# A two-batch decoder layer on eight cores: norms in two steps on ScalarE, attention by bank halves, context products in the first bank

### Which function is being tuned?

```python
# x, ctx: (16, 128, 256) f32; 16 heads of 16; mask: (16, 128)
x = layernorm(x + self_attention(layernorm(x) * g + b))   # causal, Wq Wk Wv Wo with biases
xn = rmsnorm(x) * norm_w
a = softmax(mask(xn @ wq.T, ctx @ wk.T) / 4) @ (ctx @ wv.T)
x = layernorm(x + sigmoid(xn @ wg.T) * (a @ wo.T))
combine = top-2 of softmax(x @ gate_w.T) over 8 experts, renormalised
h = gelu(x @ wd + bd) * combine                           # 8 experts of 64
x = layernorm(x + h @ wu + combine @ bu + gelu(x @ ws_d.T + bs_d) @ ws_u.T + bs_u)
```

### Which lines change?

The step after each statistic is split: ScalarE makes mean minus y while GpSimd makes the power, then scales; signs are undone in the turned copies (g and others negated). The maxima, masks and attended products are issued by halves of two banks, and output weights are permuted on the host to match. Context keys and values are made in GA, not GB. GpSimd multiplies norm_w into the query and gate weights once. The bias rows are three partitions wide, split on VectorE in two steps of 328 columns; the residual products become ScalarE copies. The Gelu runs in two halves and the shared part. The choice of the two experts uses match_replace. The orders of all engines are changed.

```diff
+            load(wq[:, 0], wq_in[:, 0], wq_ld[0])
+            load(wk[:, :, :], wk_in, wk_ld)
+            load(wq[:, 1], wq_in[:, 1], wq_ld[1])
+            sp.wait_ge(rowfill_ok, 1)
+            for h_ in range(PARTS):
+                load(rowt[h_:P:32, :], rows_in, rows_ld)
+            load(wv[:, :, :], wv_in, wv_ld)
+            load(c_t[:, :, :, :], ctx_in, kv_ld)
+            load(wb[:, 2:4], wb_in[:, 2:4], kv_ld)
...
+            def scale_weights():
+                pool.wait_ge(wqg_ld, 16)
+                pool.wait_ge(nwf_ok, 1)
+                gp.tensor_tensor(wb[:, 0:2], wb[:, 0:2], nwf[:, :].unsqueeze(1).unsqueeze(3).to_broadcast([P, 2, KC, D]),
+                                 ALU.mult).then_inc(scaled_ok, 1)
...
+            scale_weights()
...
+            def scaled(dst, src, factor):
+                return ac.activation(dst[:, :], src, ACT.Copy, scale=factor)
+
+            def below_mean(dst, src, mean):
+                return ac.activation(dst[:, :], src, ACT.Identity, scale=-1.0, bias=mean)
+
+            def centre_x(b):
+                act.wait_ge(x_ld[b], 16)
+                act.wait_ge(mv_ok[b], OF_X)
+                below_mean(xc[b], x_in[b][:, :], mv_x[b][:, 0:1]).then_inc(xn_ok[b], 1)
...
+            def norm_x(b):
+                act.wait_ge(xn_ok[b], 1)
+                act.wait_ge(rs_ok[b], OF_X)
+                scaled(xn[b], xc[b][:, :], rs_x[b][:, :]).then_inc(xn_ok[b], 1)
...
+            def keys_b(b):
+                act.wait_ge(kv_mm[b], 1)
+                ac.activation(flat(k_b[b][:, :, :]), GA[b][:, 0:HALF], ACT.Copy).then_inc(kb_sb[b], 1)
...
+            def residual_a(b):
+                act.wait_ge(vb_sb[b], 1)
+                ac.activation(GA[b][:, HALF:HALF + D], x_in[b][:, :], ACT.Copy).then_inc(vb_sb[b], 1)
...
+            def centre_a(b):
+                act.wait_ge(mv_ok[b], OF_A)
+                below_mean(yc[b], GA[b][:, HALF:HALF + D], mv_a[b][:, 0:1]).then_inc(ya_ok[b], 1)
+
+            def rms_a(b):
+                act.wait_ge(ya_ok[b], 1)
+                act.wait_ge(rs_ok[b], OF_R)
+                scaled(xr[b], yc[b][:, :], rs_r[b][:, :]).then_inc(ya_ok[b], 1)
+
+            def norm_a(b):
+                act.wait_ge(rs_ok[b], OF_A)
+                scaled(x1[b], yc[b][:, :], rs_a[b][:, :]).then_inc(ya_ok[b], 1)
+
+            def turned_xr(b):
+                act.wait_ge(turned_mm[b], 2)
+                scaled(flat(t2[b][:, :, :]), GB[b][:, 0:HALF], -1.0).then_inc(t2_sb[b], 1)
...
+            def inner(b, half):
+                act.wait_ge(h_mm[b][half], 1)
+                src = (GA[b], bank(2 * b))[half][:, 0:INNER // 2]
+                ac.activation(h[b][:, half * INNER // 2:(half + 1) * INNER // 2], src, ACT.Gelu).then_inc(h_ok[b][half], 1)
...
+            def residual_c(b):
+                act.wait_ge(h_ok[b][0], 1)
+                act.wait_ge(x2_ok[b], 2)
+                scaled(GA[b][:, 0:D], x2[b][:, :], -1.0).then_inc(h_ok[b][0], 1)
...
+            act.wait_ge(rowfill_ok, 1)
+            ac.activation(warm[:, :], neg_half[:, :], ACT.Exp)
+            act.wait_ge(vec_ld, 16)
+            centre_x(0)
+            norm_x(0)
+            centre_x(1)
+            norm_x(1)
             normed_a(0)
+            normed_a(1)
+            spread_heads()
             keys_a(0)
-            normed_a(1)
+            keys_a(1)
             values_a(0)
             turned_maxima(0, 0)
-            keys_a(1)
             weights(0, 0, 0)
             weights(0, 0, 1)
+            values_b(0)
             turned_maxima(0, 1)
-            keys_values_b(0)
+            keys_b(0)
+            residual_a(0)
             values_a(1)
             weights(0, 1, 0)
             weights(0, 1, 1)
-            gate_b(0)
+            centre_a(0)
+            rms_a(0)
+            turned_xr(0)
+            keys_b(1)
+            values_b(1)
+            residual_a(1)
             turned_maxima(1, 0)
-            keys_values_b(1)
+            centre_a(1)
+            rms_a(1)
+            turned_xr(1)
             weights(1, 0, 0)
             weights(1, 0, 1)
+            gate_b(0)
+            norm_a(0)
             turned_maxima(1, 1)
-            gate_b(1)
             weights(1, 1, 0)
             weights(1, 1, 1)
+            gate_b(1)
+            norm_a(1)
+            centre_b(0)
+            norm_b(0)
+            turned_x2(0)
             ac.activation(warm[:, :], neg_half[:, :], ACT.Gelu)
-            turned_x2(0)
+            centre_b(1)
+            inner(0, 0)
             router_tanh(0)
-            inner(0)
+            norm_b(1)
+            residual_c(0)
+            inner_shared(0)
             turned_x2(1)
+            inner(0, 1)
             router_tanh(1)
-            inner_turned(0)
-            inner(1)
-            inner_turned(1)
+            inner_shared(1)
+            inner_turned(0, 0)
+            inner(1, 0)
+            residual_c(1)
+            inner(1, 1)
+            inner_turned(1, 0)
+            inner_turned(0, 1)
+            inner_turned(1, 1)
+            centre_c(0)
+            norm_c(0)
+            centre_c(1)
+            norm_c(1)
...
+            def split_rows():
+                dve.wait_ge(rows_ld, 16 * PARTS)
+                v.scalar_tensor_tensor(out=rowu[:, :], in0=high(rowt[:, :]), scalar=below[:, :], in1=rowt[:, :], op0=ALU.mult,
+                                       op1=ALU.subtract)
+                dve.drain()
+                v.scalar_tensor_tensor(out=rowv[:, :], in0=high(rowu[:, :]), scalar=head_of[:, 2:3], in1=rowu[:, :], op0=ALU.mult,
+                                       op1=ALU.subtract).then_inc(part_ok, 1)
...
-                for a in range(2):
-                    v.tensor_tensor(tn[b][:, :, a, :], ut[b][:, a, :, 0, :],
-                                    rec[b][:, a, :].unsqueeze(2).to_broadcast([P, KC * 4, DH]), ALU.mult)
+                v.tensor_tensor(tn[b][:, :, :, :].rearrange("p n a d -> p a n d"), ut[b][:, :, :, 0, :],
+                                rec[b][:, :, :].unsqueeze(3).to_broadcast([P, 2, NJ * 4, DH]), ALU.mult)
...
+            def choice(b):
+                v.match_replace(left[b][:, :], top8[b][:, :], lg[b][:, :], -FAR)
+                dve.drain()
+                v.tensor_scalar(chosen[b][:, :], left[b][:, 0:NE], -FAR, 0.5, ALU.is_equal, ALU.mult)
...
             statistics_x(0)
             statistics_x(1)
-            norm_x(0)
+            negate_g()
             normed_a(0)
-            norm_x(1)
-            queries_a(0)
             normed_a(1)
+            queries_a(0, 0)
+            split_rows()
+            queries_a(0, 1)
+            maxima(0, 0, 1)
             maxima(0, 0, 0)
-            maxima(0, 0, 1)
+            queries_a(1, 0)
             masks()
-            queries_a(1)
-            attended(0, 0)
+            queries_a(1, 1)
             maxima(0, 1, 0)
             maxima(0, 1, 1)
+            attended(0, 0)
             statistics_a(0)
-            norm_a(0)
-            normed_b(0)
+            attended(0, 1)
             queries_b(0, 0)
             queries_b(0, 1)
-            attended(0, 1)
+            maxima(1, 0, 1)
             maxima(1, 0, 0)
-            maxima(1, 0, 1)
             statistics_a(1)
-            norm_a(1)
-            normed_b(1)
             queries_b(1, 0)
             queries_b(1, 1)
             maxima(1, 1, 0)
             maxima(1, 1, 1)
             attended(1, 0)
             add_b(0)
-            norm_b(0)
             attended(1, 1)
+            add_b(1)
             logits(0)
-            router_choice(0)
-            add_b(1)
+            choice(0)
             router_weights(0)
-            norm_b(1)
             weighted(0, 0)
+            logits(1)
             weighted(0, 1)
-            logits(1)
-            router_choice(1)
+            choice(1)
             router_weights(1)
             weighted(1, 0)
             weighted(1, 1)
-            inner_turned(0)
-            inner_turned(1)
             statistics_c(0)
-            norm_c(0)
+            mean_c(0)
             statistics_c(1)
-            norm_c(1)
+            mean_c(1)
...
+            def causal_half(pattern, j):
+                for s in range(2):
+                    for jq in range(NR):
+                        i = (jq + 2 * s) % NR
+                        g, o = slice(32 * i, 32 * i + 32), slice(32 * jq, 32 * jq + 32)
+                        off = OFF + 32 * (i - jq)
+                        mm(S[o, 2 * j + s, :, :, :].rearrange("p c a k -> p (c a) k"), identb[g, g],
+                           pattern[g, off:off + P].unsqueeze(1).to_broadcast([32, 4, P]), start=True, stop=False,
+                           skip_group_check=True)
...
+            def attend(n, b, j):
+                pe.wait_ge(e_ok[b][j], n + 1)
                 if n == 0:
                     pe.wait_ge(va_sb[b], 1)
-                    pe.wait_ge(weight_ok[b], 1)
+                    pe.wait_ge(ones_ok[b], 1)
+                else:
```

(191 more changed lines are left out.)

459 lines of the change are left out of this document (226 added, 233 removed).

### Where does the old version spend its time?

How to read it: one execution, slowest core, us unless ns; L and a number is a source line. 1 busy time by engine, 2 the same in 40 slices (tenths; PEclk the granted TensorE clock), 3 DMA queues, 4 the chain that set the end, 5 groups by cost and what they waited for, 6 DMA issues and landing times.

```text
span 68.1 us, 1492 instructions; the slowest of 8 cores (66.9 to 68.1 us)
## 1 busy us (share of the span) xinstructions
PE 55.1 (81%) x586; PEld 37.7 (55%) x586; DVE 43.4 (64%) x135; ACT 20.8 (31%) x39; POOL 13.0 (19%) x28
## 2 busy tenths in 40 slices
PE   3997889999889699998958976726999699999500
PEld 1332849775676468795645754405753076678300
DVE  4971988970289784599664995558775145564630
ACT  0192240069000476020592036942100322520000
POOL 5787993000000240000500000030003000001130
PEclk9999999999999999999999999997555799999997
DMA  0877999998000000000000000000000000000022
GB/s 0 203 178 193 327 250 361 324 320 305 16 0 10 0 0 0 10 0 0 0 0 0 0 0 10 0 0 0 0 0 0 0 0 0 0 0 0 5 72 77
DMA packets 2317, 4.53 MB, mean 66 GB/s; under 512 B 516, under 2 KB 1028, under 8 KB 2312
## 3 DMA queue, kind: packets, MB, share of 16 engines
q1 hardware_dynamic: 2016, 4.40, 21.3%
q10 hardware_dynamic: 296, 0.06, 0.4%
HBM read 4.19 MB, written 0.26 MB: 65 GB/s over the span
## 4 chain that ended last, share of the span: by engine, by line
PE 53%; DVE 26%; issue 6%; ACT 5%; DVEq 3%; POOL 2%; POOLq 1%; ACTq 0%
PE G L552 15%; DVE nm L354 10%; PE S L560 7%; PE G L546 6%; PE G L675 3%; PE S L650 3%; ACT e L257 3%; PE G L714 3%; DVE ut L359 2%; DVE o_t L367 2%; PE G L556 2%; PE G L760 2%; PE S L755 1%; DVE q_a L346 1%; PE G L773 1%
## 5 line engine op out<-in xcount | busy, mean ns | idle before, releaser
L354 DVE TENSOR_REDUCE nm<-S 128x8 bf16<-128x1024 f32 x8 | 9.3, 1208 | 0.9 <-PE S L631 0.6
L552 PE MATMUL G<-wdn,t 128*128 128x72 f32 (+1 forms) x16 | 7.1, 581 | 0.0
L560 PE MATMUL S<-ones_bf 128*128 128x512 bf16 x12 | 5.1, 615 | 1.1 <-DVE ones_bf L468 1.1
L359 DVE STREAM_TRANSPOSE ut<-G 128x512 f32<-128x512 f32 x4 | 2.8, 712 | 3.9 <-PE G L675 3.9
L179 POOL TENSOR_TENSOR rs_r<-mv_r,neg_half 128x1 f32<-128x1 f32 x2 | 1.1, 548 | 21.2 <-DVE mv_a L374 21.2
L253 ACT ACTIVATE nmt<-G 128x128 bf16<-128x128 bf16 x4 | 1.1, 277 | 12.7 <-PE G L638 12.7
L552 PEld LDWEIGHTS G<-wdn,t 128*128 128x128 f32 x16 | 3.5, 260 | 1.9 <-issue 1.8
L546 PE MATMUL G<-t,wa 128*128 128x128 f32 x32 | 4.1, 281 | 0.6 <-ACT t L229 0.6
L257 ACT ACTIVATE e<-S,key_bias 128x1024 f32<-128x1024 f32 x4 | 4.2, 1112 | 1.1 <-PE S L661 1.1
L179 POOL TENSOR_TENSOR rs_b<-mv_b,neg_half 128x1 f32<-128x1 f32 x2 | 1.1, 547 | 17.3 <-DVE mv_b L323 17.3
L546 PEld LDWEIGHTS G<-t,wa 128*128 128x128 f32 x32 | 3.7, 191 | 1.0 <-ACT t L229 0.9
(11 more groups left out here) (141 smaller groups left out, 114.7 us busy)
## 6 DMA issues: line engine op xcount, KB each, us to landing
wb<-in_wb SPq DMA_DIRECT2D x2, 512.0 KB, 8.1
wa<-in_wa SPq DMA_DIRECT2D x3, 256.0 KB, 4.9
wup<-in_wup SPq DMA_DIRECT2D x1, 640.0 KB, 10.9
wdn<-in_wdn SPq DMA_DIRECT2D x1, 584.0 KB, 9.8
x_in<-in_x SPq DMA_DIRECT2D x2, 128.0 KB, 2.3
c_t<-in_ctx SPq DMA_DIRECT2D x1, 256.0 KB, 5.8
wo_a<-in_wo_a SPq DMA_DIRECT2D x1, 256.0 KB, 7.9
wb<-in_wb SPq DMA_DIRECT2D x1, 256.0 KB, 8.8
```

Of the source, the lines that this page charges most:

```text
L354: v.tensor_reduce(nm[b][:, 2 * j:2 * j + 2, 0:HP], S[:, 2 * j:2 * j + 2, :, :, :].rearrange("p r c a k -> p r (c a) k"), op=ALU.max, axis= ...
L359: v.transpose(ut[b][:, :, :, :, :].rearrange("p a n s d -> p (a n s d)"), GB[b]).then_inc(u_rd[b], 1)
L552: last = mm(dst, src[:, k, :], w[:, k, :], start=start and k == 0, stop=(k == KC - 1), skip_group_check=True)
L560: mm(bank(r).rearrange("p (n k) -> p n k", k=P), ones_bf[:, :], ones_bf[:, :].unsqueeze(1).to_broadcast([P, 4, P]), start=True, stop=True)
```

### How long did it take before?

| quantity | before |
|---|---|
| device time, median of 3 (lowest to highest) | 70.43 us (70.11 to 70.75) |
| profiled execution, slowest core (1), span of its instructions | 68.1 us |
| spans of all cores | 66.9 to 68.1 us |
| mean granted TensorE clock, core 0 / core 1 (spans 67.1 / 68.1 us) | 0.975 / 0.943 |
| granted clock of core 1, 0 to 42 us / 42 to 54 / 54 to 62 | 1.00 / 0.72 / 1.00 |
| TensorE busy in 16 to 25 / 25 to 34 / 34 to 42 / 42 to 54 us | 7.69 / 8.65 / 5.92 / 9.48 us |
| row maxima, VectorE, 128x8 of 128x1024 | 8 of 1208 ns |
| norm step after self attention, VectorE, from PSUM | 4 of 544 ns |
| weighting of turned xr, VectorE | 2 of 424 ns |
| power -0.5 on GpSimd | 547 ns each |
| copy PSUM to SBUF 128x256, ScalarE | about 390 ns |
| table load, ScalarE | 2 of 1283 ns |
| row splitting on GpSimd | 2 of 2012 ns |
| output product after context attention, batch 0, at 42.06 us | 1.12 us |
| transposes of x against the identity as residual, self attention, in the chain | 0.43 us |

### What happened to the run time?

The edit saved 3.3% of the run time.

The changed kernel takes 68.16 us (67.91 to 68.35, 4 runs) against 70.59 (70.11 to 70.97, 4 runs): a ratio of 0.9665, 95% interval 0.9609 to 0.9722, or 2.43 us less.

The account below looks back on a forecast made before the run. The prediction took one dependent chain per batch, two interleaved on in-order engines, as the bound, TensorE having 53% of the chain that ended last. 1.0 + 1.3 + 1.7 = 4.0 us off 70.43 gave 66.4 us, range 64.5 to 68.7.

Parts of the forecast that it names:

- the sum of 4.0 us: Whole kernel: start 1.0, middle 1.3 and end 1.7 us won, off 70.43 us.
- The end, 1.7 us in the sum: Expert stage: seven fillers and the split Gelu keep TensorE busier, last residual products leave it; 1.7 us won.
- at similar latency, so each link stays about as long: Middle: ScalarE takes VectorE's two norms after attention (0.54 us each) and weighting of t (0.42 us), links not growing.
- The middle, 1.3 us: Attention, both batches: shorter VectorE queue, context products off the waiting bank, residual product (0.43 us per batch) off TensorE; 1.3 us.
- The start, 1.0 us: Up to the first normed x: fewer warm-ups, norm on ScalarE in two steps, batch 1's 2.09 us norm ended; 1.0 us.
- three fewer warm-up matmuls: Start: twelve warm-ups held TensorE until 6.16 us with x ready at 4.85; nine save 3 x 0.43 us.
- The way to a slower kernel: Overloaded in-order ScalarE, fillers at low clock ahead of the turn: 71.5 us; chance of over 1% slower 0.05.

### Why was the prediction right, and which steps missed?

The forecast was 66.4 us, range 64.5 to 68.7, faster; 68.16 was measured. The direction and the range held, the sum of 4.0 us was too large: 2.43 came. The gain came from the end of the kernel, more than was forecast there, while the start gave almost nothing; so part of the fit of the total is two misses that offset each other.

**The main cause.** The expert stage, from the turn of the first x2 (the normed output of the context attention, transposed by TensorE) to the last output statistics, fell from 17.06 to 14.66 us (medians over the cores); before that turn the changed kernel is no earlier (46.6 against 46.0 us). Two things made it. First, TensorE's clock: before, TensorE idled 1.3 us ahead of that turn and then ran at 1.2 GHz for several us, with a granted clock of 0.81 over the stage on the slowest core; five filler matmuls (products that nobody reads) put there alone, in the kernel before, gave 1.00 and 15.88 us on all cores, and 69.72 us for 70.67 (the interval of that ratio just includes 1). Taken out of the changed kernel (with the two later ones), the fillers left it at 73.62 us or more, slower than before the change, and its stage at a median of 17.03 us: without a held clock the rearrangement gains nothing there. Second, at full clock both times, the other 1.22 us. TensorE's idle time in the stage fell from 1.91 us to 0.76, and its work stayed the same, 13.97 and 13.91 us without fillers, although two residual products left it; putting those back cost 0.84 us of stage and gave 69.31 us. What took their place is in part the down products, now split: with their bias rows those of batch 1 take 2.55 us of the chain that ended last, against 1.95 before. That, and which of the new orders closed the idle time, is read from the traces and was not run apart.

**The end, 1.7 us in the sum.** Right in mechanism, too small in size for the stage: it measured 2.40 us. The forecast capped it because cores with a mean clock of 0.975 ended only 1 us earlier; but those had a low stretch too (a clock of 0.90 over the stage), so they were no sample of a full clock. Less a new wait of 0.94 us ahead of the stage, 1.46 us was left.

**That new wait was not in the sum.** The forecast had it that ScalarE takes the norms "at similar latency, so each link stays about as long". From the first z (the gated output of the context attention) to the turn of x2 it takes 3.76 us against 2.82. The first step of the norm stands 0.87 us behind batch 1's gate and norm in ScalarE's order, and ScalarE's two steps from SBUF take 0.51 us each, not the estimated 0.4. With the norm put ahead of them it took 3.08 us, so 0.68 of the 0.94 us is ScalarE's queue and 0.26 the link in two steps; but the stage behind it grew by 0.56: most of the wait only moved from one batch to the other.

**The middle, 1.3 us.** Nearly right: 27.98 us from the first exponentials to z became 26.91 to 26.97 on the three cores where nothing else happened, a gain of 1.0 us. Which of the forecast's reasons made it (VectorE's shorter queue, the freed bank, the residual product) no run separates. What the forecast missed is that the scaling of the weights on GpSimd can meet VectorE's mask steps. On five cores a step of 0.16 or 0.28 us then took 1.27 to 1.98, and the median gain was 0.70. With the scaling started after those steps all eight cores took 26.80 to 27.23 us, and the kernel 67.43 to 67.71 us for 67.91 to 68.35. The forecast had seen the like in the kernel before (a norm of x of 2.09 us beside GpSimd's row pass) and counted only on its end.

**The start, 1.0 us.** Wrong in size. x is turned 0.67 us earlier, but the first exponentials start 0.17 us earlier in the median and 0.9 us later on the slowest core. The step that failed is the one that counted three fewer warm-up matmuls as time won. Nine instead of twelve in the kernel before, and nothing else, put the first maxima 0.9 us later (median) and gave 70.42 to 72.17 us for 70.20 to 70.94: on five cores the projections behind them ran at the lower clock. In the changed kernel mask products and one more filler follow the turn at once, and on seven of eight cores its first query projections had a median of 275 ns. On core 1, the slowest, x landed late (3.86 us), TensorE idled 0.84 us ahead of the turn, and the first of its query projections took 421 ns: 6.05 us from turn to maxima, against 4.56 before on that core. Two more things, read from the traces and not run apart: batch 1's keys, 1.06 us of products, now stand ahead of the first maxima, so that TensorE is busy without a gap there (core 7, 5 to 10 us) and the stretch from turn to maxima takes 5.1 us in the median for 4.7; and core 3 waited 1.38 us for the key weights at 8.31 us.

**The way to a slower kernel** (fillers at the low clock, a full ScalarE) did not come: the late fillers followed each other at 0.21 us, so at the high clock, inside a wait that is there anyway.

### What carries over to other kernels?

Where TensorE waits for a chain of small steps, look at the granted clock of the products behind the wait on every core: here five fillers inside the wait were worth as much as the whole rearrangement behind it (1.18 and 1.22 us), and the rewrite, which lengthens the wait from 1.3 to 1.9 us, gained nothing in that stage without them. A product taken off pays in full only where TensorE does not wait for another engine: the two residual products were worth 0.84 us, the two fillers in the same stage nothing. Work handed to GpSimd has to be placed by what VectorE does in the same time, not by when its inputs land.

### What did the runs show of the hardware?

- Whether the clock fell differed from core to core for the same program. After the same idle stretch of 1.90 us, five cores of one execution fell to half clock, one of them for nearly 17 us of nearly full work, and three kept it. In the kernel before it fell on all eight cores, on core 1 at about 46.8 us, with 1.30 us of idling ahead of the turn at 46.02 and 0.57 behind it. What decides is not shown. The same matmul (128x512, bf16) followed the one before it after 0.43 us in the warm-up and after 0.21 as a late filler. The Trainium skill, "TensorE: Matmul & The Clock Gate", section "Wait — 56ns, not 53.3ns?", states 426.7 ns cold and 215.7 ns warm for 512 columns back to back, and the trace agrees.
- The granted clock column can read 1.00 in the first microseconds while the matmuls are slow: with nine warm-ups core 7 shows 1.00 from 6 to 10 us while its products took 421 ns and not 275. On core 0 of the same execution it shows 0.50 from 8 to 10 us, and the products took 421 ns too. Early in a kernel the durations tell the clock.
- A VectorE step that reads only SBUF was held until GpSimd's pass over the weights ended (16.72 and 16.71 us), while the queries, read from PSUM beside the same kind of pass, took their usual 0.48 us (core 6: pass from 15.03 to 16.96, queries at 15.78). The Trainium skill, "SBUF — State Buffer", section "Who interferes with whom", calls the port pair that these two engines share an exclusive lock, with VectorE steps of one SBUF input outside its two-port modes free of it; the traces agree.
- A ScalarE pass over 128x256 took 0.46 to 0.51 us where its scale or bias stands in a column, and 0.37 to 0.39 us where both are constants. Whether it reads PSUM or SBUF made less of a difference: with a column 0.475 us from PSUM and 0.50 from SBUF, and the residual copy from SBUF to PSUM with a constant scale took 0.38.
